# Attention sums over incoming edges: row chains replaced by scans over features turned in PSUM

## The chip, the cores and the metric

The kernel runs on one core of a Trainium2 chip. The core has TensorE (PE, with its weight load PEld), VectorE (DVE), ScalarE (ACT), GpSimd (POOL), SyncE (SP) and 16 DMA engines; SBUF and PSUM are its memories. The metric is device time in microseconds (us).

## The reference

A graph layer with an MLP and then two attention layers run over 12,500 nodes of 256 features and 200,000 edges, which come sorted by destination. The change touches only the two attention layers, 4 heads of 64 features in the first and 1 head of 256 in the second:

```python
h = (x @ W).reshape(n, heads, -1)
al_s = jnp.einsum('nhf,hf->nh', h, a_src)
al_d = jnp.einsum('nhf,hf->nh', h, a_dst)
e = jax.nn.leaky_relu(al_s[src] + al_d[dst], NEG_SLOPE)
m = jax.lax.stop_gradient(jax.ops.segment_max(e, dst, num_segments=n))
ex = jnp.exp(e - m[dst])
denom = jax.ops.segment_sum(ex, dst, num_segments=n)
alpha = ex / (denom[dst] + 1e-16)
out = jax.ops.segment_sum(h[src] * alpha[:, :, None], dst, num_segments=n)
```

So for every edge the features of its source node are fetched, weighted with an exponential and summed over the edges of one destination.

## The kernel before

The program is one sequence of stages with a barrier between them: `edge_chains` and `node_mlp` (the first layer), `attention` for layer 1, `close_first`, `attention` for layer 2, `close_last`. `attention` is written once and called for both layers, with H = 4 and H = 1.

In `attention` the edges lie on 128 partitions, each with a run of EA = 1563 consecutive edges, so that one "row" k holds one edge per partition. A row in SBUF is W = 256 + 2H wide: the source node's features, then H source scores (later the weights), then H places for running maxima. Rows are taken in groups, one of 23, 54 of 28 and then 14, 7 and 7 (`TAPER`), in four slots of the tile `rows`.

Each engine runs its own queue in written order, and semaphores tie them together. GpSimd issues one indirect gather per row from `table` into `rows` (L154); before the first gather of a group it waits until the slot's last use is stored (`stored`) and chained (`chained`). VectorE waits for a group's gathers and runs `maxima`: z (L247, source plus destination score), the leaky maximum (L248), running maxima forward into `fw` (L252) and back into `rows` (L254), the exponents `zm` (L256) and the carry's exponent `fa` (L258). ScalarE makes weights and carry factor by Exp (L193, L196). Then the features are multiplied by the weights: in layer 1 VectorE does 43% of the rows, four at a time (`weigh`, L267), ScalarE the rest (L201); in layer 2 ScalarE does all. `chain_rows` on VectorE then adds row after row: row k becomes row k - 1 times `same` plus row k (L297), where `same` is 1 if the destination goes on and 0 if it changes; `carry` brings in the group before (L272, or L275 to L279). SP stores a chained group to `sums` (L139). At the stage's head `prepare` (layer 1 only, L217 to L233) makes `same` and `off` in the last slot's memory, and `destination_scores` spreads the destination's scores by H scans over 1563 (L241). At its end the partial sums that cross partitions are put right: GpSimd's gather into `fix` (L160) waits for all stores.

## Time and profile before

| what | value |
|---|---|
| median of three runs | 6230.92 us (6225.48 to 6267.72) |
| profiled execution, its own time | 6230.0 us |
| span from first to last instruction in it | 6227.2 us |
| gathers of layer 1, first to last | 1614.9 to 3685.2 us |
| gathers of layer 2, first to last | 4041.8 to 6023.9 us |

The profiled execution is within 1 us of the median, and its span leaves 2.8 us outside. Times in the rows are from the span's start. Busy time counts what an engine executes, not what it waits for; a wait is shown ahead of the instruction that it delayed, with what ended it.

### The profile page before, as it was taken

The numbers are of one execution on the slowest core, as the hardware profiler recorded it, in microseconds if no ns is written. First come the engines' busy times: TensorE is split into PE (matmuls) and PEld (weight loads), VectorE is DVE, ScalarE is ACT, GpSimd is POOL, SyncE is SP. The second block draws the span as 40 slices with busy tenths as digits, with TensorE's granted clock in tenths as the row PEclk, the third lists the DMA queues.
The fourth block names the chain that finished last, engine by engine and source line by source line (L and its number), as shares of the span: only waits on it lengthen the run. The fifth ranks groups of instructions, "written<-read, shape, count | busy, mean of one in ns | idle before, by whom it ended". The sixth has DMA issues, their size and how long they took to land. (4 is left out here: it accounts for less than half of the span.)

```text
span 6227.2 us, 42385 instructions
## 1 busy us (share of the span) xinstructions
PE 1522.4 (24%) x7221; PEld 1232.9 (20%) x7221; DVE 3555.2 (57%) x9177; ACT 2369.5 (38%) x7344; POOL 3975.2 (64%) x3933
## 2 busy tenths in 40 slices
PE   5777699999200000000000005500000000000000
PEld 4555588888200000000000004400000000000000
DVE  8999577777455555555555564434444434444345
ACT  7995222222244444444444433322323323233230
POOL 1330344444577777777777757577777777777766
PEclk9999899999655555555555557755555555555555
DMA  9999533333366665666555655456666665666658
GB/s 337 374 368 361 174 123 121 124 116 122 120 201 204 217 205 198 201 210 214 200 199 200 216 179 150 113 178 216 200 218 205 204 219 199 213 210 199 222 204 299
DMA packets 355603, 1281.80 MB, mean 206 GB/s; under 512 B 82833, under 2 KB 175057, under 8 KB 328369
## 3 DMA queue, kind: packets, MB, share of 16 engines
q1 hardware_dynamic: 165104, 755.82, 32.6%
q0 software_dynamic: 180224, 471.12, 25.8%
q10 hardware_dynamic: 10048, 52.70, 2.1%
q14 instruction: 190, 1.55, 0.1%
q8 instruction: 37, 0.61, 0.0%
HBM read 676.19 MB, written 603.14 MB: 205 GB/s over the span
## 5 line engine op out<-in xcount | busy, mean ns | idle before, releaser
L154 POOL DMA_INDIRECT rows<-table_d,k_src x3126 | 3100.6, 992 | 952.2 <-issue 921.4
L297 DVE SCALAR_TENSOR_TENSOR rows<-rows,k_same 128x260 f32<-128x260 f32 (+1 forms) x3010 | 1507.4, 501 | 320.2 <-ACT rows L201 4.1
L201 ACT ACTIVATE rows<-rows 128x64 f32<-128x64 f32 (+1 forms) x5127 | 1486.3, 382 | 0.1
L193 ACT ACTIVATE rows<-zm 128x28 f32<-128x28 f32 (+4 forms) x116 | 31.6, 272 | 2579.9 <-DVE zm L256 2579.9
L172 PE MATMUL pB<-diag,k_ones 128*128 128x512 f32 (+1 forms) x4 | 2.9, 820 | 4088.4 <-DVE diag L307 4088.4
L247 DVE TENSOR_TENSOR z<-rows,ad 128x28 f32<-128x28 f32 (+4 forms) x116 | 27.6, 238 | 1628.3 <-DMA rows<-table_d,k_src 1628.3
L172 PEld LDWEIGHTS pB<-diag,k_ones 128*128 128x128 f32 x4 | 1.0, 312 | 4089.1 <-DVE diag L307 4089.1
L1075 POOL DMA_INDIRECT lone_ea<-in_ea,k_gather x196 | 204.7, 1044 | 444.4 <-DVE mid_feat L1288 369.4
L700 PE MATMUL pH<-hT_pre,w1h 128*128 128x256 f32 x1568 | 409.8, 418 | 136.5 <-ACT hT_pre L578 122.8
L1174 PE MATMUL pM<-w,hid 128*128 128x256 f32 x1568 | 361.5, 384 | 1.9 <-issue 1.1
L700 PEld LDWEIGHTS pH<-hT_pre,w1h 128*128 128x128 f32 x1568 | 319.7, 210 | 212.0 <-ACT hT_pre L578 141.3
L1118 PE MATMUL pM<-fT,w1e 128*128 128x256 f32 x1568 | 361.6, 384 | 0.0
L644 POOL DMA_INDIRECT dst_rows<-in_dst,full_i x98 | 145.7, 1487 | 308.4 <-DVE full_i L759 280.5
L1174 PEld LDWEIGHTS pM<-w,hid 128*128 128x128 f32 x1568 | 295.4, 191 | 56.8 <-ACT hid L1186 16.0
L1118 PEld LDWEIGHTS pM<-fT,w1e 128*128 128x128 f32 x1568 | 291.7, 191 | 52.7 <-issue 16.6
L1419 POOL DMA_INDIRECT acc_c<-sums_d,k_gather x196 | 221.3, 1129 | 67.9 <-issue 57.8
L890 DVE SCALAR_TENSOR_TENSOR run<-run,joins,duo 128x96 f32<-128x96 f32 x783 | 243.8, 311 | 3.4 <-DMA rows_d<-run 2.5
L890 DVE SCALAR_TENSOR_TENSOR run<-run,parts_off,duo 128x96 f32<-128x96 f32 x783 | 243.7, 311 | 0.0
L1190 ACT ACTIVATE root<-var 128x2 f32<-128x2 f32 x98 | 19.9, 203 | 573.8 <-DVE var L1247 573.8
L267 DVE TENSOR_TENSOR rows<-rows 128x1024 f32<-128x1024 f32 x168 | 196.0, 1221 | 13.0 <-ACT rows L193 13.0
L1186 ACT ACTIVATE hid<-hid 128x512 f32<-128x512 f32 x196 | 122.7, 626 | 147.9 <-DVE hid L1312 146.1
L867 DVE TENSOR_TENSOR duo<-ea 128x768 f32<-128x768 f32 x196 | 178.3, 951 | 0.1
(245 smaller groups left out, 3354.7 us busy)
## 6 DMA issues: line engine op xcount, KB each, us to landing
sums_d<-rows SPq DMA_DIRECT2D x54, 3696.0 KB, 12.4
sums_d<-rows SPq DMA_DIRECT2D x54, 3612.0 KB, 12.0
ea<-in_ea SPq DMA_DIRECT2D x98, 768.0 KB, 8.7
rows_d<-run SPq DMA_DIRECT2D x97, 768.0 KB, 7.2
pre_d<-pre ACTq DMA_DIRECT2D x49, 1024.0 KB
pre_in<-pre_d SPq DMA_DIRECT2D x49, 1024.0 KB, 4.9
rows<-table_d,k_src POOLq DMA_INDIRECT x3126, 2.9
hrow_c<-table_d SPq DMA_DIRECT2D x98, 256.0 KB, 4.4
```

Source lines behind the costliest of these rows:

```text
L154: p.indirect_dma_start(out=rows[:, g.slot, k, :], out_offset=None, in_=table, in_offset=bass.IndirectOffsetOnAxis(ap=keep["src"][:, e:e + ...
L201: ins = a.activation(part, part, ACT.Copy, scale=here[:, k, XF + h:XF + h + 1])
L267: v.tensor_tensor(part, part, by, ALU.mult).then_inc(weighed_dve, 1)
L297: v.scalar_tensor_tensor(out=to, in0=here[:, k - 1, 0:V], scalar=keep["same"][:, e:e + 1], in1=to, op0=ALU.mult, op1=ALU.add).then_inc(cha ...
L644: g.indirect_dma_start(out=rows[:, b % 2, q, :], out_offset=None, in_=tiles_of("dst"), in_offset=bass.IndirectOffsetOnAxis(ap=full_i[:, b ...
L700: mm = pe.matmul(pH[k % 4][:, 0:N2], w1h[:, i, k * P:(k + 1) * P], hT[:, n % 2, i, :], start=(i == 0), stop=(i == 1))
L867: v.tensor_tensor(duo[:, g % 2, m, :, :], ea[:, g % BUFS, 0:G:2, :], ea[:, g % BUFS, 1:G:2, :], op).then_inc(paired, 1)
L890: v.scalar_tensor_tensor(out=run[:, g % BUFS, k, m, :], in0=before, scalar=by[:, e:e + 1], in1=duo[:, g % 2, m, k, :], op0=op0, op1=op1).t ...
L1075: g.indirect_dma_start(out=lone_ea[:, n % 2, t, i, :], out_offset=None, in_=io["ea"], in_offset=bass.IndirectOffsetOnAxis(ap=keep["gather" ...
L1118: mm = pe.matmul(pM1[kk][:, h * N2:(h + 1) * N2], w1e[:, i, cols], fT[:, at.par, i, :], start=False, stop=(i == 1), skip_group_check=True)
L1174: mm = pe.matmul(pM2[:, t * XF:(t + 1) * XF], hid[:, at.par, k, t * P:(t + 1) * P], w2[:, k, :], start=(k == 0), stop=(k == HC - 1), skip_ ...
L1419: g.indirect_dma_start(out=self.acc[:, n // PER % 2, j % self.CH, :], out_offset=None, in_=self.rows, in_offset=bass.IndirectOffsetOnAxis( ...
```

## The change

Groups are now 23 rows each, 68 per layer (EA = 1564), without a taper, in three slots. The features are treated in four quarters (`PARTS`) of 64 (`PD`). For each quarter VectorE multiplies the group's rows by their weights and writes the product turned, feature by feature with the 23 rows of a feature next to each other, into a PSUM tile `turned` of 64 x 24 (`turn`); the 24th place, ahead of a feature's rows, takes the sum so far times the carry factor. One scan over the 1536 elements (`add_up`) then does for 64 features what the row chain did: state times `mask` plus `turned`, into `totals` in SBUF. The mask holds `same` once per feature and 0 in the 24th place; ScalarE writes it a group ahead (`spread_mask`). ScalarE copies `totals` back into `rows`, turned again, and no longer multiplies features. Leaky scores, forward maxima and weights lie in PSUM. The weights are summed by scans of their own (`sum_weights`). `Chain.mark` counts an instruction without waiting for it.

The core of the diff:

```diff
 BIG = 1e30
 LN_EPS = 1e-5
 PAD_NODE = 1 << 20
-GROUP = 28
-TAPER = (14, 7, 7)
-SLOTS = 4
+GROUP = 23
+SLOTS = 3
...
-        self.EA = -(-edges // P)
+        self.EA = -(-edges // (GROUP * P)) * GROUP
...
-        body = self.EA - sum(TAPER)
-        sizes = [body % GROUP] * (body % GROUP > 0) + [GROUP] * (body // GROUP) + list(TAPER)
-        self.groups = []
-        for n, size in enumerate(sizes):
-            self.groups.append(Group(n, sum(sizes[:n]), size, sizes))
+        self.groups = [Group(n) for n in range(self.EA // GROUP)]
...
-    def __init__(self, n, first, size, sizes):
-        self.n, self.first, self.size, self.end = n, first, size, first + size
+    def __init__(self, n):
+        self.n, self.first, self.end = n, n * GROUP, (n + 1) * GROUP
         self.slot, self.use = n % SLOTS, n // SLOTS
-        self.landed = 16 * sum(sizes[n % SLOTS:n + 1:SLOTS])
+        self.landed = 16 * GROUP * (self.use + 1)
...
-    def __call__(self, ins):
+    def mark(self, ins):
         ins.then_inc(self.sem, 1)
         self.n += 1
+        return self.n
+
+    def wait(self):
         self.eng.wait_ge(self.sem, self.n)
+
+    def __call__(self, ins):
+        self.mark(ins)
+        self.wait()
...
-    by_vector = [0 if H == 1 else 4 * max(1, round(0.43 * g.size / 4)) for g in groups]
-    by_scalar = [g.size - n for g, n in zip(groups, by_vector)]
...
         z = sb("z_", [P, GROUP, H])
...
-        fw = sb("fw_", [P, H, GROUP])
...
-        before = sb("before_", [P, V])
+        carried_w = sb("carried_w_", [P, H])
+        totals = sb("totals_", [P, PARTS, PD, 1 + GROUP])
+        mask = sb("mask_", [P, 2, PD, 1 + GROUP])
...
-        pB, pT, pO = pb("pB_"), pb("pT_"), pb("pO_")
+        turned = [pb(f"turned{i}_", 3 * 512) for i in range(2)]
+        pB, pT = pb("pB_"), pb("pT_")
+        pO = turned[0][:, 0:512]
+        leaky = pB[:, 0:GROUP * H].rearrange("p (k h) -> p k h", h=H)
+        fw = pB[:, P:P + H * GROUP].rearrange("p (h k) -> p h k", h=H)
+        weights = pT[:, 0:GROUP * H].rearrange("p (k h) -> p k h", h=H)
...
-                sp.wait_ge(chained, g.end - 1)
+                sp.wait_ge(rowed, PARTS * (g.n + 1))
                 sp.dma_start(outv[:, g.first * W:g.end * W],
-                             rows[:, g.slot, 0:g.size, :].rearrange("p k w -> p (k w)")).then_inc(stored[g.slot], 16)
+                             rows[:, g.slot, :, :].rearrange("p k w -> p (k w)")).then_inc(stored[g.slot], 16)
...
                     p.wait_ge(stored[g.slot], 16 * g.use)
-                    p.wait_ge(chained, groups[g.n - SLOTS].end)
-                for k in range(g.size):
+                    p.wait_ge(moved, g.n - SLOTS + 1)
+                for k in range(GROUP):
...
-            pe.wait_ge(chained, EA - 1)
-            ends = rows[:, last.slot, last.size - 1, :]
+            pe.wait_ge(rowed, PARTS * len(groups))
+            ends = rows[:, last.slot, GROUP - 1, :]
...
+            def spread_mask(g):
+                if g.n > 1:
+                    a.wait_ge(summed, PARTS * (g.n - 1))
+                held = keep["same"][:, g.first:g.end].unsqueeze(1).to_broadcast([P, PD, GROUP])
+                a.activation(mask[:, g.n % 2, :, 1:], held, ACT.Copy).then_inc(masked, 1)
+
+            if layer == 1:
+                a.wait_ge(prepared, 1)
+            spread_mask(groups[0])
             for g in groups:
-                here = rows[:, g.slot, 0:g.size, :]
                 a.wait_ge(zm_ready, g.n + 1)
-                a.activation(here[:, :, XF:V], zm[:, 0:g.size, :], ACT.Exp).then_inc(w_ready, 1)
+                a.activation(weights, zm[:, :, :], ACT.Exp).then_inc(w_ready, 1)
                 if g.n:
                     a.wait_ge(fa_ready, g.n)
                     a.activation(fade[:, :], fa[:, :], ACT.Exp).then_inc(fade_ready, 1)
-                a.wait_ge(w_ready, g.n + 1)
-                for k in range(by_vector[g.n], g.size):
-                    for h in range(H):
-                        part = here[:, k, h * D:(h + 1) * D]
-                        ins = a.activation(part, part, ACT.Copy, scale=here[:, k, XF + h:XF + h + 1])
-                    ins.then_inc(weighed_act, 1)
+                if g is not last:
+                    spread_mask(groups[g.n + 1])
+                for q in range(PARTS):
+                    a.wait_ge(summed, PARTS * g.n + q + 1)
+                    a.activation(rows[:, g.slot, :, q * PD:(q + 1) * PD],
+                                 totals[:, q, :, 1:].rearrange("p d k -> p k d"), ACT.Copy).then_inc(rowed, 1)
...
+            def before(g):
+                return rows[:, groups[g.n - 1].slot, GROUP - 1, :]
+
             def maxima(g):
-                here, n = rows[:, g.slot, 0:g.size, :], g.size
-                prev = rows[:, groups[g.n - 1].slot, groups[g.n - 1].size - 1, :]
+                here, off = rows[:, g.slot, :, :], keep["off"]
                 v.wait_ge(gath_in[g.slot], g.landed)
-                link(v.tensor_tensor(z[:, 0:n, :], here[:, :, XF:V], ad[:, g.first:g.end, :], ALU.add))
-                link(v.scalar_tensor_tensor(out=z[:, 0:n, :], in0=z[:, 0:n, :], scalar=0.2, in1=z[:, 0:n, :],
-                                            op0=ALU.mult, op1=ALU.max))
+                link(v.tensor_tensor(z[:, :, :], here[:, :, XF:V], ad[:, g.first:g.end, :], ALU.add))
+                link(v.scalar_tensor_tensor(out=leaky, in0=z[:, :, :], scalar=0.2, in1=z[:, :, :], op0=ALU.mult, op1=ALU.max))
                 for h in range(H):
-                    start = prev[:, V + h:V + h + 1] if g.n else -BIG
-                    link(v.tensor_tensor_scan(fw[:, h, 0:n], keep["off"][:, g.first:g.end], z[:, 0:n, h], start, ALU.add, ALU.max))
+                    start = before(g)[:, V + h:V + h + 1] if g.n else -BIG
+                    link.mark(v.tensor_tensor_scan(fw[:, h, :], off[:, g.first:g.end], leaky[:, :, h], start, ALU.add, ALU.max))
+                link.wait()
                 for h in range(H):
-                    link(v.tensor_tensor_scan(here[:, ::-1, V + h], keep["off"][:, g.first + 1:g.end + 1][:, ::-1],
-                                              fw[:, h, 0:n][:, ::-1], -BIG, ALU.add, ALU.max))
-                v.tensor_tensor(zm[:, 0:n, :], z[:, 0:n, :], here[:, :, V:W], ALU.subtract).then_inc(zm_ready, 1)
+                    link.mark(v.tensor_tensor_scan(here[:, ::-1, V + h], off[:, g.first + 1:g.end + 1][:, ::-1],
+                                                   fw[:, h, ::-1], -BIG, ALU.add, ALU.max))
+                link.wait()
+                v.tensor_tensor(zm[:, :, :], leaky, here[:, :, V:W], ALU.subtract).then_inc(zm_ready, 1)
                 if g.n:
-                    v.scalar_tensor_tensor(out=fa[:, :], in0=prev[:, V:W], scalar=keep["off"][:, g.first:g.first + 1],
+                    v.scalar_tensor_tensor(out=fa[:, :], in0=before(g)[:, V:W], scalar=off[:, g.first:g.first + 1],
                                            in1=here[:, 0, V:W], op0=ALU.add, op1=ALU.subtract).then_inc(fa_ready, 1)
 
-            def weigh(g):
-                here = rows[:, g.slot, 0:g.size, :]
+            def sum_weights(g):
+                here = rows[:, g.slot, :, :]
                 v.wait_ge(w_ready, g.n + 1)
-                for k in range(0, by_vector[g.n], 4):
-                    part = here[:, k:k + 4, 0:XF].rearrange("p k (h d) -> p k h d", h=H)
-                    by = here[:, k:k + 4, XF:V].unsqueeze(3).to_broadcast([P, 4, H, D])
-                    v.tensor_tensor(part, part, by, ALU.mult).then_inc(weighed_dve, 1)
-
-            def carry(g, prev, to):
...
-            def chain_rows(g):
...
+                if g.n:
+                    v.wait_ge(fade_ready, g.n)
+                    link(v.tensor_tensor(carried_w[:, :], before(g)[:, XF:V], fade[:, :], ALU.mult))
+                    v.sem_inc(moved, 1)
+                for h in range(H):
+                    start = carried_w[:, h:h + 1] if g.n else 0.0
+                    link.mark(v.tensor_tensor_scan(here[:, :, XF + h], keep["same"][:, g.first:g.end], weights[:, :, h],
+                                                   start, ALU.mult, ALU.add))
+
+            def turn(g, q):
+                h = q * H // PARTS
+                into = turned[q % 2][:, :].rearrange("p (d k) -> p d k", k=1 + GROUP)
+                if g.n:
+                    link.mark(v.tensor_scalar(into[:, :, 0], totals[:, q, :, GROUP], fade[:, h:h + 1], None, ALU.mult))
+                else:
+                    link.mark(v.memset(into[:, :, 0], 0.0))
+                return link.mark(v.tensor_tensor(into[:, :, 1:].rearrange("p d k -> p k d"), rows[:, g.slot, :, q * PD:(q + 1) * PD],
+                                                 weights[:, :, h:h + 1].to_broadcast([P, GROUP, PD]), ALU.mult))
+
+            def add_up(g, q, at):
+                v.wait_ge(vec, at)
+                if not q:
+                    v.wait_ge(masked, g.n + 1)
+                if g.n:
+                    v.wait_ge(rowed, PARTS * (g.n - 1) + q + 1)
+                v.tensor_tensor_scan(totals[:, q, :, :].rearrange("p d k -> p (d k)"), mask[:, g.n % 2, :, :].rearrange("p d k -> p (d k)"),
+                                     turned[q % 2][:, :], 0.0, ALU.mult, ALU.add).then_inc(summed, 1)
+
+            def running_sums(g):
+                ready_at = [turn(g, 0), turn(g, 1)]
+                for q in range(PARTS):
+                    add_up(g, q, ready_at[q])
+                    if q + 2 < PARTS:
+                        v.wait_ge(summed, PARTS * g.n + q + 1)
+                        ready_at.append(turn(g, q + 2))
 
...
-                weigh(g)
-                chain_rows(g)
+                                    rows[:, g.slot, GROUP - 1, V:W].unsqueeze(2).to_broadcast([P, H, P]), ALU.mult).then_inc(tops_ready, 1)
+                sum_weights(g)
+                running_sums(g)
```

The queue of VectorE in layer 1, one full group before (`rows` are the gathered rows; scans are listed as SCALAR_TENSOR_TENSOR in these listings):

```order
L247 TENSOR_TENSOR z<-rows,ad 128x112
L248 SCALAR_TENSOR_TENSOR z<-z 128x112
L252 SCALAR_TENSOR_TENSOR fw<-k_off,rows,z 128x28 x4
L254 SCALAR_TENSOR_TENSOR rows<-k_off,fw 128x28 x4
L256 TENSOR_TENSOR zm<-z,rows 128x112
L258 SCALAR_TENSOR_TENSOR fa<-rows,k_off 128x4
L267 TENSOR_TENSOR rows<-rows 128x4x256 x3
L275 TENSOR_TENSOR before<-rows,fade 128x256
L278 TENSOR_TENSOR before<-rows,fade 128x4
L279 TENSOR_TENSOR rows<-rows,before 128x260
L297 SCALAR_TENSOR_TENSOR rows<-rows,k_same 128x260 x27
```

Each group thus ends in a chain of one instruction per row; none of this stands in the queue any more but the maxima. From the weight scans to the end of a group the queue of VectorE in the changed kernel reads (`turned_1` stands for both PSUM tiles, `pT` holds the weights):

```order
L289 SCALAR_TENSOR_TENSOR rows<-k_same,carried_w,pT 128x23 x4
L296 TENSOR_SCALAR turned_1<-totals,fade 128x64
L299 TENSOR_TENSOR turned_1<-rows,pT 128x23x64
L296 TENSOR_SCALAR turned_1<-totals,fade 128x64
L299 TENSOR_TENSOR turned_1<-rows,pT 128x23x64
L308 SCALAR_TENSOR_TENSOR totals<-mask,turned_1 128x1536
L296 TENSOR_SCALAR turned_1<-totals,fade 128x64
L299 TENSOR_TENSOR turned_1<-rows,pT 128x23x64
L308 SCALAR_TENSOR_TENSOR totals<-mask,turned_1 128x1536
L296 TENSOR_SCALAR turned_1<-totals,fade 128x64
L299 TENSOR_TENSOR turned_1<-rows,pT 128x23x64
L308 SCALAR_TENSOR_TENSOR totals<-mask,turned_1 128x1536 x2
```

The three products in SBUF and 27 chain steps gave way to four carry columns, four turned products and four long scans, the first two products ahead of the first scan.

The queue of ScalarE from the start of layer 1, before:

```order
L193 ACTIVATE rows<-zm 128x23x4
L201 ACTIVATE rows<-rows 128x64 x60
L193 ACTIVATE rows<-zm 128x28x4
L196 ACTIVATE fade<-fa 128x4
L201 ACTIVATE rows<-rows 128x64 x64
```

The multiplications L201 fill most of that queue. In the changed kernel it begins so, where `pT` holds the weights and `k_same` the mask of one element per row:

```order
L202 ACTIVATE mask<-k_same 128x64x23
L209 ACT_TABLE_LOAD
L209 ACTIVATE pT<-zm 128x92
L202 ACTIVATE mask<-k_same 128x64x23
L217 ACTIVATE rows<-totals 128x23x64 x4
L209 ACTIVATE pT<-zm 128x92
L212 ACTIVATE fade<-fa 128x4
```

The 60 to 64 multiplications of a group went, and the mask of the next group stands ahead of the four copies of this one.

## Rows read from the trace of the kernel before

**Rows 1.** The page: busy us (share of the span) and instructions per engine.

```profile
PE 1522.4 (24%) x7221; PEld 1232.9 (20%) x7221; DVE 3555.2 (57%) x9177; ACT 2369.5 (38%) x7344; POOL 3975.2 (64%) x3933
```

**Rows 2.** Stretches of gathers, layer 1 and 2: us, busy us (instructions) per engine, rates.

```profile
1614.90:3685.20 2070.30, 0.79 (x2) 0.50 (x2) 1172.37 (x2493) 862.92 (x3625) 1594.43 (x1563) 0.50 0.60 203
...
4041.80:6023.90 1982.10, 0.00 (x0) 0.00 (x0) 842.07 (x1891) 640.32 (x1663) 1506.17 (x1563) 0.50 0.62 207
```

**Rows 3.** Gathers L154, layer 1 and 2: ns min/median/max, first and last start.

```profile
L154 POOL DMA_INDIRECT rows<-table_d,k_src x1563: 942/946/3704, 1614.9 to 3684.2; - x196
...
L154 POOL DMA_INDIRECT rows<-table_d,k_src x1563: 942/946/3336, 4041.8 to 6022.8; - x196
```

**Rows 4.** Timeline, one group of layer 1: start us, us, engine, line, operation.

```profile
3658.21 0.28 DVE L247 TENSOR_TENSOR z<-rows,ad 128x112 f32<-128x112 f32 x1 [12.93 <-DMA rows<-table_d,k_src]
...
3661.77 3.50 DVE L267 TENSOR_TENSOR rows<-rows 128x1024 f32<-128x1024 f32 x3 [0.23 <-ACT rows L193]
3662.96 1.98 POOL L154 DMA_INDIRECT rows<-table_d,k_src  x1 [0.30 <-issue]
```

**Rows 5.** Timeline, the head of layer 1.

```profile
1619.96 2.22 POOL L154 DMA_INDIRECT rows<-table_d,k_src  x1 [0.30 <-issue]
...
1622.02 3.41 DVE L221 TENSOR_TENSOR_SCAN rows<-k_same 128x1562 f32<-128x1562 f32 x1
1622.48 3.70 POOL L154 DMA_INDIRECT rows<-table_d,k_src  x1 [0.30 <-issue]
...
1630.29 13.77 DVE L241 TENSOR_TENSOR_SCAN ad<-k_same,ad 128x1563 f32<-128x1563 f32 x4
...
1641.66 3.15 POOL L154 DMA_INDIRECT rows<-table_d,k_src  x1 [0.30 <-issue]
```

**Rows 6.** Timeline, the node stage.

```profile
1203.28 1.26 POOL L1075 DMA_INDIRECT lone_ea<-in_ea,k_gather  x1 [0.30 <-issue]
1203.64 0.68 DVE L1317 TENSOR_TENSOR res<-x_rows,h_rows 128x512 f32<-128x512 f32 x1
...
1208.69 1.00 POOL L1090 DMA_INDIRECT first_d<-k_ald,k_first  x1 [0.30 <-issue]
1208.87 0.69 DVE L1312 TENSOR_TENSOR hid<-pM,pre_in 128x512 f32<-128x512 f32 x1 [0.92 <-PE pM L1118]
```

**Rows 7.** VectorE by shape, layer 1, then layer 2: busy us, mean ns, idle before.

```profile
L267 DVE TENSOR_TENSOR rows<-rows 128x1024 f32<-128x1024 f32 x168 | 196.0, 1221 | 13.0 <-ACT rows L193 13.0
...
L275 DVE TENSOR_TENSOR before<-rows,fade 128x256 f32<-128x256 f32 x57 | 23.9, 420 | 0.1
...
L241 DVE TENSOR_TENSOR_SCAN ad<-k_same,ad 128x1563 f32<-128x1563 f32 x4 | 13.7, 3416 | 0.1
...
L254 DVE TENSOR_TENSOR_SCAN rows<-k_off,fw 128x23 f32<-128x23 f32 x4 | 0.8, 208 | 0.1
...
L256 DVE TENSOR_TENSOR zm<-z,rows 128x28 f32<-128x28 f32 x54 | 11.4, 212 | 1.8
...
L248 DVE SCALAR_TENSOR_TENSOR z<-z 128x28 f32<-128x28 f32 x54 | 10.1, 187 | 1.9
...
L256 DVE TENSOR_TENSOR zm<-z,rows 128x7 f32<-128x7 f32 x2 | 0.3, 171 | 0.1
```

**Rows 8.** ScalarE by shape, layer 2.

```profile
L193 ACT ACTIVATE rows<-zm 128x28 f32<-128x28 f32 x54 | 13.7, 254 | 1292.9 <-DVE zm L256 1292.9
...
L193 ACT ACTIVATE rows<-zm 128x7 f32<-128x7 f32 x2 | 0.4, 214 | 11.7 <-DVE zm L256 11.7
```

**Rows 9.** Timeline, the fix gathers at the ends of layer 1 and 2.

```profile
3718.55 0.94 POOL L160 DMA_INDIRECT fix<-sums_d,k_head  x1 [33.38 <-DMA sums_d<-rows]
...
6039.49 0.94 POOL L160 DMA_INDIRECT fix<-sums_d,k_head  x1 [15.70 <-DMA sums_d<-rows]
```

**Rows 10.** The page: DMA issues, KB each, median us to landing.

```profile
sums_d<-rows SPq DMA_DIRECT2D x54, 3696.0 KB, 12.4
...
rows<-table_d,k_src POOLq DMA_INDIRECT x3126, 2.9
```

35 lines of the change are left out of this document (5 added, 30 removed).

## The prediction

> **What bounds the kernel now.** I read the engines' shares first: GpSimd is the busiest with 64%, VectorE has 57% [rows 1]. The reader is to see that no engine is full over the whole span, so the two attention stages, two thirds of it, are read by themselves. In the table of stretches GpSimd issues 1563 gathers in 2070.3 us in layer 1 and 1563 in 1982.1 us in layer 2; VectorE is busy for only 1172 and 842 us of these [rows 2]. GpSimd hardly waits in between: 2070.3 less 1594.4 busy leaves 475.9, 0.304 us ahead of each gather, and in layer 2 it is the same 475.9. VectorE waits for gathers (12.93 us ahead of one group) [rows 4]. So the rate of gather issue is the bound, and VectorE and ScalarE matter where they touch it.
>
> They do touch it. The median gather takes 0.946 us in both layers [rows 3]; 1563 at that are 1478.6 us. Layer 1 holds 115.8 us more, layer 2 27.6. The timeline shows where: a gather that began beside three 1.22 us products took 1.98 us [rows 4], and beside the long scans in the stage's head single gathers took 3.70 and 3.15 us [rows 5]. What these VectorE operations share is two tensor inputs in SBUF. In the node stage a gather that met the 0.68 us sum L1317, both inputs in SBUF, took 1.26 us, while an indirect transfer beside the 0.69 us sum L1312, which is as large but reads one input from PSUM, took 1.00 [rows 6]. So I take it that a VectorE operation with two SBUF inputs holds up the descriptors of a gather, and that one with a single SBUF input doesn't.
>
> **The change, part by part.** *Removed:* the products L267 and the row chain L297, both with two SBUF inputs. In their place come the product into `turned` (one input is `weights`, in PSUM), the scans (mask in SBUF, `turned` in PSUM) and maxima that work on `leaky` and `fw` in PSUM. Still with two SBUF inputs are the first sum z, the leaky maximum, `fa` and `carried_w`, all under 0.3 us; I cost them at nothing and at 0.3 us a group, 20 us a layer, as the upper end. The preparation and the destination scores stay: in layer 1 seven gathers from 2.22 to 3.70 us at 1619.96 to 1641.66 hold 13.9 us over the median [rows 5], in layer 2 one of 3.336 holds 2.4 [rows 3]. What goes is 115.8 - 13.9 = 101.9 and 27.6 - 2.4 = 25.2, together **127 us**.
>
> *Added on GpSimd:* 68 groups of 23 are 1564 rows, one gather more per layer at 0.946 + 0.304 = 1.25 us: **2.5 us**.
>
> *VectorE per group.* This must stay under GpSimd's 23 x 1.25 = 28.75 us, or VectorE becomes the bound. A tensor product of 1024 takes 1.221 us and one of 256 0.42 [rows 7], 1.043 ns per element, so one of 23 x 64 = 1472 takes 1.221 + 448 x 1.043 ns = 1.69 us, and the 64-element carry column 0.22. A scan of 1563 took 3.416 us [rows 7]; 1536 are 3.36. Reading an input from PSUM adds nothing: L1312 took 0.69 us, L1317 0.68 [rows 6]. Four of each are 4 x (1.69 + 0.22 + 3.36) = 21.1 us. Before them come maxima and exponentials, 3.56 us from z to the first product at 28 rows in layer 1 [rows 4], then `carried_w` and four weight scans of 0.21 us [rows 7], about 1.05. Sum: **25.7 us** in layer 1. Layer 2 has one scan where layer 1 has four, nine fewer at 0.21: 23.8. So VectorE has 3.0 and 5.0 us to spare per group and goes on waiting for gathers; all of its new work is hidden under them. If the cover goes, each microsecond over 28.75 costs 68 us in its layer.
>
> The unknown is the product's write, which steps 96 bytes from one PSUM element to the next: no row of before shows that. The bounds are the contiguous 1.69 us and the nearest row with a step, zm L256 of layer 2, which reads one element per gathered row: 0.212 us for 28 against 0.171 for 7, 1.95 ns each, where the contiguous L248 needs 0.187 for 28 [rows 7]. At that rate a product takes 0.171 + 1465 x 1.95 ns = 3.03 us, 5.4 more per group. I take 1.69: the stepped row is an SBUF read, this is a PSUM write with contiguous reads. The 3.03 is a rival below.
>
> *ScalarE per group:* exponentials, one mask of 1472 and four turns back. Its stepped write L193 took 0.254 for 28 and 0.214 for 7 [rows 8], 1.9 ns each, so a 1472-element copy costs at most 3.0 us; five are 15 of 28.75. Behind the last copy of a group ScalarE's queue holds the next group's Exp, which VectorE needs about 3 us after that group's z. z itself comes 3 us after the last scan, so the copy is over by then.
>
> *Waits and slots.* VectorE's scans now wait for ScalarE's mask and for the copy of the same quarter of the group before; behind them in its queue stand the next product and the next group's maxima. Both were issued a group earlier, so I cost them at nothing; without that cover a scan would wait one copy, 3.0 us. SP's store now waits for the fourth copy, and GpSimd for that store. With three slots group n's gathers wait for the store of n - 3. That group's gathers end at 0, VectorE is through at 29, ScalarE at 31, the store at 42 (a store of 3696 KB lands after 12.4 us [rows 10], so 10.2 for 3036); GpSimd comes to the slot at 57.5. There are 15 us to spare.
>
> *The end.* The tapered groups of 14, 7 and 7 go. In layer 1 the last gather ends at 3685.2 and the fix gather, which needs every store, starts at 3718.55, 33.4 us on; in layer 2 it is 15.7 [rows 3, 9]. Now the last group has 23 rows: landing 2.9 [rows 10], VectorE 25.7 and 0.7 for the diagonal, the last copy 2, store and issue 10.8, sum 42.1: **+8.7 us**. In layer 2: 2.9 + 23.8 + 0.3 + 2 + 10.8 = 39.8: **+24.1 us**.
>
> Sum: -127.1 + 2.5 + 8.7 + 24.1 = -91.8. The profiled execution took 6230.0 us, 0.9 under the median of the runs shown, so the forecast is **6138 us**. Note that layer 2 by itself gains nothing: its 25 us go into the end. The case's own range: 40 us up for the short two-input operations; 10 down for the two ends, since neighbouring operations overlap (three L267 in 3.50 us instead of 3.66 [rows 4]), and 16 for the head's stretches, which hang on which gather meets which scan: 6112 to 6178.
>
> **Rivals.** *The stepped write is slow.* Then VectorE takes 31.1 us per group in layer 1 and becomes the bound; in layer 2 29.2, just over. Layer 1: the first z at about 1660 (23 gathers, 13.9 of head, landing), 68 x 31.1 = 2115, then 14.4 for diagonal, copy and store: the fix starts at 3790 where it started at 3718.55, +71. Layer 2: first z at about 4076, 68 x 29.2 = 1986, 14.0: 6076 against 6039.5, +37. Together 6230 + 108 = **6338 us**, slower by 1.7%. It decides from 28.75 us per group on: 3.05 us over 4 x 1472 elements, 0.52 ns more for each. For it speaks that ScalarE's and VectorE's stepped accesses both show about 1.9 ns [rows 7, 8]; against it that those are in SBUF.
> The Trainium skill has a rule that speaks for this rival ("SBUF — State Buffer", section "Door 1: The DMA port swizzle"): SBUF is read in lines of 16 bytes and PSUM in lines of 8, each access that moves to a new line pays, and patterns that aren't contiguous in PSUM slow matmuls much. The SBUF half agrees with the 1.95 ns above; that VectorE pays it on a PSUM write, no row shows. By that rule the time would be this rival's 6338, without it 6138.
>
> *The gain is partly eaten.* The write costs something in between (VectorE near 28.75 to 30 in layer 1), or the short two-input operations stretch more than I allow: half of the 127 is lost, about **6200 us**, within 1%.
>
> *One SBUF input is enough.* If the scans hold up gathers as those of the head did, each of 8 x 68 scans stretches one gather by 3.15 - 0.95 = 2.2 us: 1197 us more, **7335**. The L1312 row speaks against it [rows 6]; only its 0.69 us are shorter than the 3.36.
>
> **How the numbers follow.** A measurement of this kernel can tell about 1% from no change, 62 us. Forecast 0.56, of which 0.50 is faster by over 1% and 0.06 within; slow write 0.24, of which 0.16 is slower by over 1% (its low end shares the middle) and 0.08 within; partly eaten 0.16, 0.06 of it faster, 0.09 within, 0.01 slower; one input enough 0.04, slower. So faster 0.56, same 0.23, slower 0.21. The forecast's own 6112 to 6178 would hold too little, so the range goes up past the slow write's 6338: 6110 to 6345.
>
> **What would show it.** Right: gathers at 0.95 us beside scans and products, a mean gather under 0.96 in both layers; products near 1.69 and scans near 3.36 us; z still waiting for gathers in every group; gather stretches of about 1969 and 1958 us; fix gathers some 42 and 40 us behind the last gather. Wrong: products near 3 us and GpSimd idle until a store (slow write), or gathers of 2 to 3 us through the groups (one input enough). A store that GpSimd waits for while VectorE idles would show the three slots too few; by the 15 us above it shouldn't come.

## The result, and the profile after

The changed kernel takes 6145.8 us in the median against 6245.8 for the kernel before on the same chip: ratio **0.983, 95% interval 0.980 to 0.986**. The median counts all ten executions; two of them, at 6817.5 and 8042.2 us, lay far above the other eight (6124.7 to 6167.9, median 6130.1) and are left out of the ratio. The profiled execution took 6133.3 us, its span 6130.2, which is 97.0 less than before; the forecast was 6138, or 91.8 less.

Executions of all kernels here, whatever the change, spread over some 30 to 45 us, much of it in the stages ahead of the attention (the first gather stands at about 1615 us in one profile and at 1649 in another of the same kernel). So where a few tens of microseconds count, I also give the **attention time** of a profile: from the first gather to the fix gather, both layers added, which leaves those stages out. Before it is 2103.6 + 1997.7 = 4101.3 us; in the changed kernel 2008.9 + 1996.0 = 4004.9. Some spread is left in it: layer 2 before took 1997.7 us, and 2004.6 in an experiment that leaves its instructions as they are.

The page's busy time and instructions per engine, which answer to [rows 1]:

```profile
PE 1521.0 (25%) x7221; PEld 1232.7 (20%) x7221; DVE 4658.2 (76%) x8059; ACT 3168.3 (52%) x2937; POOL 3852.2 (63%) x3935
```

VectorE is busy for 1103 us more than before and ScalarE for 799 more, with fewer instructions; GpSimd for 123 less with two more. The kernel that loads its engines more is the faster one. The two stretches of gathers, busy us (instructions) of PE, PEld, VectorE, ScalarE and GpSimd, then rates, against [rows 2]:

```profile
1615.60:3584.50 1968.90, 0.80 (x2) 0.50 (x2) 1608.20 (x1960) 1145.54 (x470) 1492.62 (x1564) 0.50 0.64 214
3947.90:5905.60 1957.70, 0.00 (x0) 0.00 (x0) 1495.30 (x1340) 1141.20 (x468) 1481.49 (x1564) 0.50 0.63 208
```

The gathers themselves (ns min/median/max, first and last start), against [rows 3], and their busy time in both layers together, before and after:

```profile
L162 POOL DMA_INDIRECT rows<-table_d,k_src x1564: 942/946/3703, 1615.6 to 3583.4; - x196
...
L162 POOL DMA_INDIRECT rows<-table_d,k_src x1564: 942/946/3870, 3947.9 to 5904.6; - x196
```

```profile
L154 POOL DMA_INDIRECT rows<-table_d,k_src x3126 | 3100.6, 992 | 952.2 <-issue 921.4 <-DVE rows L297 30.8
...
L162 POOL DMA_INDIRECT rows<-table_d,k_src x3128 | 2974.1, 951 | 952.8 <-issue 952.8
```

The median is the 946 ns of before. 1564 at that are 1479.5 us, so GpSimd's busy time holds 13.1 us over the median in layer 1 (115.8 before) and 2.0 in layer 2 (27.6 before). A group of layer 1 on the timeline (start us, us, engine, line, operation, and in brackets the wait ahead), against [rows 4]:

```profile
2522.38 0.25 DVE L265 TENSOR_TENSOR z<-rows,ad 128x92 f32<-128x92 f32 x1 [4.27 <-DMA rows<-table_d,k_src]
...
2525.95 0.36 DVE L296 TENSOR_SCALAR turned<-totals,fade 128x64 f32<-128x64 f32 x1
...
2528.08 1.69 DVE L299 TENSOR_TENSOR turned<-rows,pT 128x1472 f32<-128x1472 f32 x1
2528.41 0.95 POOL L162 DMA_INDIRECT rows<-table_d,k_src  x1 [0.30 <-issue]
...
2529.68 3.35 DVE L308 TENSOR_TENSOR_SCAN totals<-mask,turned 128x1536 f32<-128x1536 f32 x1
2530.91 0.95 POOL L162 DMA_INDIRECT rows<-table_d,k_src  x1 [0.30 <-issue]
...
2540.20 6.59 DVE L308 TENSOR_TENSOR_SCAN totals<-mask,turned 128x1536 f32<-128x1536 f32 x2
...
2543.58 7.62 ACT L217 ACTIVATE rows<-totals 128x1472 f32<-128x1472 f32 x2 [1.39 <-DVE totals L308]
...
2551.22 0.25 DVE L265 TENSOR_TENSOR z<-rows,ad 128x92 f32<-128x92 f32 x1 [4.43 <-DMA rows<-table_d,k_src]
```

Gathers that start in the middle of a product or a scan take 0.95 us, and VectorE still waits for gathers at z, in 135 of the 136 groups. I put each gather to the VectorE instruction that it overlaps longest, and call it stretched when it takes over 45 ns more than the 942 of the shortest: 1489 fall to scans and 785 to products, and none of these is stretched. What is left over the median stands at the heads of the layers, where the scans still have two SBUF inputs (seven gathers in layer 1, one in layer 2). VectorE's and ScalarE's new instructions by shape (busy us, mean ns, idle before), in the place of [rows 7, 8]:

```profile
L308 DVE TENSOR_TENSOR_SCAN totals<-mask,turned 128x1536 f32<-128x1536 f32 x544 | 1806.3, 3341 | 0.0
L299 DVE TENSOR_TENSOR turned<-rows,pT 128x1472 f32<-128x1472 f32 x544 | 916.2, 1684 | 0.0
...
L296 DVE TENSOR_SCALAR turned<-totals,fade 128x64 f32<-128x64 f32 x536 | 197.3, 368 | 9.6
...
L217 ACT ACTIVATE rows<-totals 128x1472 f32<-128x1472 f32 x544 | 2088.9, 3863 | 1273.3 <-DVE totals L308 1273.3
L202 ACT ACTIVATE mask<-k_same 128x1472 f32<-128x1472 f32 x136 | 196.6, 1446 | 43.8 <-DVEq L250 32.8 <-PEq L61 11.0
```

The product and the scan are as forecast, the carry column and ScalarE's copy are not. The ends of the layers on the timeline, against [rows 9]:

```profile
3583.38 0.95 POOL L162 DMA_INDIRECT rows<-table_d,k_src  x1 [0.30 <-issue]
3586.19 0.26 DVE L265 TENSOR_TENSOR z<-rows,ad 128x92 f32<-128x92 f32 x1 [4.17 <-DMA rows<-table_d,k_src]
...
3604.15 6.59 DVE L308 TENSOR_TENSOR_SCAN totals<-mask,turned 128x1536 f32<-128x1536 f32 x2
3607.53 7.62 ACT L217 ACTIVATE rows<-totals 128x1472 f32<-128x1472 f32 x2 [1.39 <-DVE totals L308]
...
3624.49 0.94 POOL L168 DMA_INDIRECT fix<-sums_d,k_head  x1 [40.17 <-issue]
...
5943.95 0.94 POOL L168 DMA_INDIRECT fix<-sums_d,k_head  x1 [38.43 <-issue]
```

From the last gather's end (3584.33) the 40.17 us are 1.86 to z, 24.55 on VectorE, 4.41 for the last copy and 9.34 for store and issue (the profile puts this wait down to "issue", but GpSimd has nothing else to do until the store has landed).

### The profile page after: what moved, and what is told of

The parts are those of the page before. It is cut to its first block and busy times, and to the rows that moved or that the text cites. A ratio compares the mean times of both kernels' runs of the same rounds, so it can differ in the third digit from the quotient of the medians.

```text
span 6130.2 us, 34527 instructions
## 1 busy us (share of the span) xinstructions
PE 1521.0 (25%) x7221; PEld 1232.7 (20%) x7221; DVE 4658.2 (76%) x8059; ACT 3168.3 (52%) x2937; POOL 3852.2 (63%) x3935
## 5 line engine op out<-in xcount | busy, mean ns | idle before, releaser
L162 POOL DMA_INDIRECT rows<-table_d,k_src x3128 | 2974.1, 951 | 952.8 <-issue 952.8
L217 ACT ACTIVATE rows<-totals 128x1472 f32<-128x1472 f32 x544 | 2088.9, 3863 | 1273.3 <-DVE totals L308 1273.3
L308 DVE TENSOR_TENSOR_SCAN totals<-mask,turned 128x1536 f32<-128x1536 f32 x544 | 1806.3, 3341 | 0.0
L299 DVE TENSOR_TENSOR turned<-rows,pT 128x1472 f32<-128x1472 f32 x544 | 916.2, 1684 | 0.0
L265 DVE TENSOR_TENSOR z<-rows,ad 128x92 f32<-128x92 f32 (+1 forms) x136 | 30.5, 224 | 716.3 <-DMA rows<-table_d,k_src 716.3
L209 ACT ACTIVATE pT<-zm 128x92 f32<-128x92 f32 (+1 forms) x136 | 30.1, 222 | 378.1 <-DVE zm L275 378.1
L202 ACT ACTIVATE mask<-k_same 128x1472 f32<-128x1472 f32 x136 | 196.6, 1446 | 43.8 <-DVEq L250 32.8
L296 DVE TENSOR_SCALAR turned<-totals,fade 128x64 f32<-128x64 f32 x536 | 197.3, 368 | 9.6
## 6 DMA issues: line engine op xcount, KB each, us to landing
sums_d<-rows SPq DMA_DIRECT2D x68, 3036.0 KB, 10.6
```

Source lines behind the costliest of these rows:

```text
L162: p.indirect_dma_start(out=rows[:, g.slot, k, :], out_offset=None, in_=table, in_offset=bass.IndirectOffsetOnAxis(ap=keep["src"][:, e:e + ...
L202: a.activation(mask[:, g.n % 2, :, 1:], held, ACT.Copy).then_inc(masked, 1)
L217: a.activation(rows[:, g.slot, :, q * PD:(q + 1) * PD], totals[:, q, :, 1:].rearrange("p d k -> p k d"), ACT.Copy).then_inc(rowed, 1)
L296: link.mark(v.tensor_scalar(into[:, :, 0], totals[:, q, :, GROUP], fade[:, h:h + 1], None, ALU.mult))
L299: return link.mark(v.tensor_tensor(into[:, :, 1:].rearrange("p d k -> p k d"), rows[:, g.slot, :, q * PD:(q + 1) * PD], weights[:, :, h:h ...
L308: v.tensor_tensor_scan(totals[:, q, :, :].rearrange("p d k -> p (d k)"), mask[:, g.n % 2, :, :].rearrange("p d k -> p (d k)"), turned[q % ...
```

## Experiments

Theory: a VectorE operation whose two tensor inputs both lie in SBUF holds up the gather that meets it. Rivals: the work itself (number, size, destination of VectorE's instructions) does it, or the three slots and the shape of the queue make the gain.

**The weights in SBUF.** The weights' tile of the changed kernel moves from PSUM to SBUF, all else stays:

```diff
-        weights = pT[:, 0:GROUP * H].rearrange("p (k h) -> p k h", h=H)
+        weights = sb("weights_", [P, GROUP, H])
...
-                a.activation(weights, zm[:, :, :], ACT.Exp).then_inc(w_ready, 1)
+                a.activation(weights[:, :, :], zm[:, :, :], ACT.Exp).then_inc(w_ready, 1)
```

> The changed kernel with the weights in SBUF instead of PSUM, so that the four products of a group (1.68 us each) read two inputs from SBUF; nothing else differs. Theory (a VectorE operation with two SBUF inputs holds up gathers): before, 3.5 us of such products cost 89 us in 55 groups, 1.6 us a group, 0.46 us for each microsecond of them; here 6.7 us a group cost about 3.1 us in each of 136 groups, 420 us, so about 6550 us (6450 if half, 6850 if each product stretches a gather by 1.3 us), and gathers of 1.5 to 2.5 us beside products and 0.95 beside scans. Rival (the gain came from fewer instructions and semaphores): no change, 6133 us.

Measured: 6765.2 us, ratio 1.085 (1.077 to 1.092), well over the 6550 expected and near the 6850 for a gather held by every product. The gathers as a group, and a product with a gather that met it:

```profile
L162 POOL DMA_INDIRECT rows<-table_d,k_src x3128 | 3574.2, 1143 | 952.8 <-issue 952.8
```

```profile
2534.95 1.69 DVE L299 TENSOR_TENSOR turned<-rows,weights 128x1472 f32<-128x1472 f32 x1
2535.41 2.04 POOL L162 DMA_INDIRECT rows<-table_d,k_src  x1 [0.30 <-issue]
...
2538.43 3.35 DVE L308 TENSOR_TENSOR_SCAN totals<-mask,turned 128x1536 f32<-128x1536 f32 x1
2539.64 0.94 POOL L162 DMA_INDIRECT rows<-table_d,k_src  x1 [0.30 <-issue]
```

The product takes as long as in the changed kernel, but the gather beside it 2.04 us instead of 0.95. The group's 3574.2 us are 600.1 more than the changed kernel's 2974.1, or 1.10 us for each of 544 products. In the groups 542 gathers are stretched and every one of them overlaps a product; the 127 that overlap a product unstretched had all begun before it. The same instructions in the same order are now 8% slower than before: the rival of fewer instructions falls.

**The turned products in SBUF.** Now the scans get two SBUF inputs and the products keep one:

```diff
-        turned = [pb(f"turned{i}_", 3 * 512) for i in range(2)]
-        pB, pT = pb("pB_"), pb("pT_")
-        pO = turned[0][:, 0:512]
+        turned = [sb(f"turned{i}_", [P, 3 * 512]) for i in range(2)]
+        pB, pT, pO = pb("pB_"), pb("pT_"), pb("pO_")
```

> The changed kernel with the turned tile in SBUF instead of PSUM, so that the four scans of a group (3.34 us each) read two inputs from SBUF and the products write with a step into SBUF. Theory: each scan stretches one gather by 2.2 us, as the scans of the head do; 8 x 68 scans make 1197 us, so about 7330 us (7000 to 7600). The product shows whether a stepped write is slow in SBUF: 1.68 us if not, about 3.0 if it pays as the stepped reads do. Rival (fewer instructions): 6133 us, or about 6300 if the stepped write makes VectorE the bound.

Measured: 7314.0 us, ratio 1.173 (1.165 to 1.181). The products and the gathers as groups, then a product and a scan with their gathers:

```profile
L298 DVE TENSOR_TENSOR turned<-rows,pT 128x1472 f32<-128x1472 f32 x544 | 2068.3, 3814 | 0.4
...
L161 POOL DMA_INDIRECT rows<-table_d,k_src x3128 | 4106.8, 1313 | 952.8 <-issue 952.8
```

```profile
2516.31 3.82 DVE L298 TENSOR_TENSOR turned<-rows,pT 128x1472 f32<-128x1472 f32 x1
2517.28 0.95 POOL L161 DMA_INDIRECT rows<-table_d,k_src  x1 [0.30 <-issue]
...
2523.66 3.33 DVE L307 TENSOR_TENSOR_SCAN totals<-mask,turned 128x1536 f32<-128x1536 f32 x1
2524.79 2.97 POOL L161 DMA_INDIRECT rows<-table_d,k_src  x1 [0.30 <-issue]
```

The roles are exchanged: beside the product, which now writes to SBUF and lasts 3.82 us, gathers take 0.95; beside the scan 2.97. So neither the destination nor the length matters without a second SBUF input, and as the product of the run before wrote into PSUM, two reads from SBUF are enough without a write there. The gathers hold 1132.7 us more than the changed kernel's, 2.08 per scan.

**The kernel before with PSUM weights.** If the theory holds, the kernel before can have the layer-1 products' part of the gain without scans over features, slots or groups of the change. A second Exp writes the weights into PSUM, and the products L267 read them there:

```diff
+        weights = pT[:, 0:GROUP * H].rearrange("p (k h) -> p k h", h=H)
...
+                a.activation(weights[:, 0:g.size, :], zm[:, 0:g.size, :], ACT.Exp).then_inc(w_ready, 1)
                 a.activation(here[:, :, XF:V], zm[:, 0:g.size, :], ACT.Exp).then_inc(w_ready, 1)
...
-                a.wait_ge(w_ready, g.n + 1)
+                a.wait_ge(w_ready, 2 * (g.n + 1))
...
-                v.wait_ge(w_ready, g.n + 1)
+                v.wait_ge(w_ready, 2 * (g.n + 1))
...
-                    by = here[:, k:k + 4, XF:V].unsqueeze(3).to_broadcast([P, 4, H, D])
+                    by = weights[:, k:k + 4, :].unsqueeze(3).to_broadcast([P, 4, H, D])
```

> The kernel before with the weights written by a second Exp into PSUM as well, and the product L267 reading its weights there: the same 168 products of the same size, one input in PSUM. Theory (one SBUF input leaves the gathers alone): the products' stretch, some 76 to 89 us, goes: ratio about 0.987, some 6141 to 6155 us, products as long as before (1.22 us), gathers beside them at 0.95. Rival (the wide product itself, or the write into rows, holds up the gathers): gathers beside it still 1.2 to 2 us, 6230 us. The chain L297 still has two SBUF inputs.

Measured: 6153.2 us, ratio 0.985 (0.982 to 0.988). The gathers and products as groups, then three products with gathers:

```profile
L155 POOL DMA_INDIRECT rows<-table_d,k_src x3126 | 3012.3, 964 | 952.2 <-issue 922.6 <-DVE rows L299 29.5
...
L269 DVE TENSOR_TENSOR rows<-rows,pT 128x1024 f32<-128x1024 f32 x168 | 195.2, 1216 | 23.5 <-ACT rows L195 23.5
```

```profile
3572.13 3.48 DVE L269 TENSOR_TENSOR rows<-rows,pT 128x1024 f32<-128x1024 f32 x3 [0.41 <-ACT rows L195]
...
3572.26 0.94 POOL L155 DMA_INDIRECT rows<-table_d,k_src  x1 [0.30 <-issue]
3573.51 0.94 POOL L155 DMA_INDIRECT rows<-table_d,k_src  x1 [0.30 <-issue]
```

168 products of the same size in the same places, one input moved: the gathers lose 88.3 us (3100.6 before), against 88.9 that I count beside L267 in the trace of before. The attention time is 4015.4, 85.9 less. This is the cleanest test of the mechanism, since the rest of the kernel stood still but for the waits, which now count both Exps.

**The kernel before with all products on ScalarE.** One line:

```diff
-    by_vector = [0 if H == 1 else 4 * max(1, round(0.43 * g.size / 4)) for g in groups]
+    by_vector = [0 for g in groups]
```

> The kernel before with by_vector = 0 in layer 1 too: ScalarE does all products of features and weights, so the 168 wide products L267 with two SBUF inputs are gone; the row chain L297 (two SBUF inputs, 0.4 us each) stays. Theory (VectorE operations with two SBUF inputs hold up gathers): of layer 1's 115.8 us of stretch 13.9 are the head's; the chain's share is at most layer 2's 25, so about 76 us of L267's go: ratio about 0.988, some 6155 us, gathers of layer 1 at a mean near layer 2's 0.964, and up to 5 us more at layer 1's end. ScalarE then has 28 x 4 x 0.24 = 27 us per group of 35, so it isn't the bound. Rival (the number of instructions or ScalarE's load is what costs): ScalarE gets 2688 instructions more, no gain or a loss, 6230 us or more, gathers unchanged.

Measured: 6216.8 us, ratio 0.992 (0.989 to 0.995), less than expected. In the attention time 48.3 us are gained (4053.0). The gathers as a group, and the fix gather of layer 1:

```profile
L154 POOL DMA_INDIRECT rows<-table_d,k_src x3126 | 3038.0, 972 | 952.2 <-issue 935.5 <-DVE rows L297 16.5 <-DMA sums_d<-rows 0.3
```

```profile
3699.32 0.94 POOL L160 DMA_INDIRECT fix<-sums_d,k_head  x1 [46.65 <-DMA sums_d<-rows]
```

The products' 88.9 us are gone, but the gathers lost only 62.6 (3100.6 to 3038.0). In layer 1 the gathers beside the row chain L297, by the same count and over the shortest gather, went from 60 stretched by 13.0 us in all to 380 stretched by 34.6. The chain there now follows ScalarE row by row (it waits 665 us for L201, where it waited 0.9 before), so its short steps meet more gathers than when they ran back to back. Layer 2, whose instructions are the same in both kernels, went from 103 stretched by 26.7 us to 131 by 32.1 and took 6.9 us longer; that much comes without a change. Layer 1's end is 13.3 us longer (46.65 against 33.38), where I expected up to 5. Direction right, size 28 us off: the chain in layer 1 took 21.6 back, which I hadn't priced, its end 13.3 and layer 2 the 6.9, while the products gave 13 more than the 76 I had expected.

**Two slots.**

```diff
-SLOTS = 3
+SLOTS = 2
```

> The changed kernel with two slots instead of three. The waiting sum says that a slot comes free 42 us after its group's last gather in layer 1 and 40 in layer 2 (landing, VectorE, last copy, store), and then takes 28.75 us to fill: 71 and 69 us for two groups instead of 57.5, so +460 and +400 us, about 6990 us. The rival, that the store is hidden with two slots as well: 6133 us.

Measured: 7434.2 us, ratio 1.192 (1.184 to 1.200), so worse than expected, and not for the reason given. GpSimd's waits, and one group:

```profile
L162 POOL DMA_INDIRECT rows<-table_d,k_src x3128 | 2973.1, 950 | 2239.9 <-DVEq L286 1273.6 <-issue 956.8 <-DMA sums_d<-rows 9.4
```

```profile
2510.30 0.25 DVE L265 TENSOR_TENSOR z<-rows,ad 128x92 f32<-128x92 f32 x1 [14.74 <-DMA rows<-table_d,k_src]
...
2512.93 0.16 DVE L285 TENSOR_TENSOR carried_w<-rows,fade 128x4 f32<-128x4 f32 x1 [0.38 <-ACT fade L212]
...
2513.93 0.94 POOL L162 DMA_INDIRECT rows<-table_d,k_src  x1 [10.73 <-DVEq L286]
...
2539.16 0.32 SPq L147 DMA_DIRECT2D sums_d<-rows  x1
...
2549.47 0.26 DVE L265 TENSOR_TENSOR z<-rows,ad 128x92 f32<-128x92 f32 x1 [14.75 <-DMA rows<-table_d,k_src]
```

Not the store but `moved` is late (9.4 us against 1273.6): with two slots a group's gathers may start only when VectorE has used the last row that stood in their slot (`carried_w`), which it does in its work on the group before, and that needs the group before landed. Gathers and landing then follow one another: 39.2 us from z to z, of which 28.75 are gathers, 3.63 the way from z to the next gather, and the rest the landing, which now takes 7 us where it took 2 to 3. The store issued at 2539.16 runs beside the last gathers; that it slows them is likely, but wasn't tried.

**The head's scans over PSUM.** In the changed kernel `destination_scores` copies its input into the PSUM tiles first:

```diff
+                B = 3 * 512
                 for h in range(H):
-                    link(v.tensor_tensor_scan(ad[:, :, h], keep["same"][:, :], ad[:, :, h], 0.0, ALU.mult, ALU.add))
+                    held = turned[h % 2][:, 0:B]
+                    link(v.tensor_copy(held, ad[:, 0:B, h]))
+                    link(v.tensor_tensor_scan(ad[:, 0:B, h], keep["same"][:, 0:B], held, 0.0, ALU.mult, ALU.add))
+                    link(v.tensor_tensor_scan(ad[:, B:EA, h], keep["same"][:, B:EA], ad[:, B:EA, h], ad[:, B - 1:B, h], ALU.mult, ALU.add))
```

> The changed kernel with the scans of the destination scores reading their second input from PSUM (a copy of 1536 values ahead of each scan, the last 28 by a short scan in SBUF). Theory: the gathers that were 3.1 to 3.5 us beside these scans become 0.95, 9 us less in layer 1 and 2 to 3 in layer 2, so about 6121 us by the profile, too little for the timing to tell. Rival (a scan holds gathers by its length, whatever its inputs): the gathers stay at 3.1 to 3.5 us, 6133 us.

Measured: 6137.6 us, ratio 0.984 (0.975 to 0.993), no difference that the times can tell. The gathers can: 2961.6 us against 2974.1, 12.5 less. The group, and the head against [rows 5]:

```profile
L162 POOL DMA_INDIRECT rows<-table_d,k_src x3128 | 2961.6, 947 | 952.7 <-issue 952.7
```

```profile
1665.20 2.88 DVE L259 COPY turned<-ad 128x1536 f32<-128x1536 f32 x1
1668.11 3.35 DVE L260 TENSOR_TENSOR_SCAN ad<-k_same,turned 128x1536 f32<-128x1536 f32 x1
...
1668.23 0.95 POOL L162 DMA_INDIRECT rows<-table_d,k_src  x1 [0.30 <-issue]
```

The gather that begins beside this scan takes 0.95 us, where the one in [rows 5] took 3.15.

**A ring in PSUM.** These results point to a version that keeps the kernel before (row chain, taper, four slots) and lets ScalarE write every product into one of six PSUM banks, so that the chain has one SBUF input. Its core:

```diff
+                    if e >= RING:
+                        a.wait_ge(chained, e - RING + 1)
-                        part = here[:, k, h * D:(h + 1) * D]
-                        ins = a.activation(part, part, ACT.Copy, scale=here[:, k, XF + h:XF + h + 1])
+                        ins = a.activation(ring[e % RING][:, h * D:(h + 1) * D], here[:, k, h * D:(h + 1) * D], ACT.Copy,
+                                           scale=weights[:, k, h:h + 1])
...
-                        v.scalar_tensor_tensor(out=to, in0=here[:, k - 1, 0:V], scalar=keep["same"][:, e:e + 1], in1=to,
+                        v.scalar_tensor_tensor(out=to, in0=here[:, k - 1, 0:XF], scalar=keep["same"][:, e:e + 1], in1=part,
```

> A version that keeps the row chain, the taper and four slots of the kernel before, but gives the chain one SBUF input: ScalarE writes every product of features and weights into a ring of six PSUM banks, the chain's step adds the bank to the row before, and the weights are summed by scans of their own from a tile in SBUF of 92 to 112 elements. Theory: the 127 us of stretch go as in the changed kernel, but its two longer ends (20 to 33 us) and the extra gather row (2.5) don't come: -127 plus 5 to 9 for ScalarE's 0.96 us per row in layer 1's last groups: about 6110 us, ratio 0.981, mean gather 0.951. Rival: ScalarE's products (27 us of 35 per group, now tied to the chain through six banks) or the ends take the gain: 6150 us or more, with z no longer waiting for gathers.

Measured: 6118.9 us, ratio 0.981 (0.978 to 0.984). The gathers and the ends of both layers:

```profile
L159 POOL DMA_INDIRECT rows<-table_d,k_src x3126 | 2973.3, 951 | 952.2 <-issue 936.3 <-DVE rows L303 15.5 <-DVE rows L288 0.3
```

```profile
3631.29 0.94 POOL L165 DMA_INDIRECT fix<-sums_d,k_head  x1 [47.43 <-DMA sums_d<-rows]
...
5921.28 0.94 POOL L165 DMA_INDIRECT fix<-sums_d,k_head  x1 [17.28 <-DMA sums_d<-rows]
```

The stretch is gone as in the changed kernel; no gather beside the chain's steps is stretched any more. Layer 2 ends in 17.3 us instead of 38.4; layer 1's end is 14 us longer than before, not 5 to 9. The attention time is 3989.6, 15.3 under the changed kernel's.

**The ring with the head's scans over PSUM.** Both ideas together, 512 values at a time:

```diff
-                    link(v.tensor_tensor_scan(ad[:, :, h], keep["same"][:, :], ad[:, :, h], 0.0, ALU.mult, ALU.add))
+                    for i, lo in enumerate(range(0, EA, 512)):
+                        hi = min(lo + 512, EA)
+                        start = ad[:, lo - 1:lo, h] if lo else 0.0
+                        held = ring[i][:, 0:hi - lo]
+                        link(v.tensor_copy(held, ad[:, lo:hi, h]))
+                        link(v.tensor_tensor_scan(ad[:, lo:hi, h], keep["same"][:, lo:hi], held, start, ALU.mult, ALU.add))
```

> The ring version with the destination scores' scans reading PSUM copies of 512 values at a time, so that the head of a layer holds no scan over two SBUF inputs but the preparation's. Theory: the head's gathers beside these scans (12 us in layer 1, 2 to 3 in layer 2) come down to 0.95: 10 to 14 us under the ring version, about 6098. Rival (the head is bound by something else): no difference to the ring version within 3 us of gather stretch.

Measured: 6137.2 us, ratio 0.983 (0.980 to 0.985): not under the ring version's time, though its gathers are 9.5 us less (2963.8 against 2973.3) and its span 6107.8 against 6109.4. To tell these three apart they ran once more on one chip.

> The changed kernel once more, beside the ring versions on the same chip, since their differences (some 20 us, 0.3%) are under what two separate comparisons with the kernel before can tell. Expected: ratio 0.983 to 0.985 to the kernel before, gather stretches of 1969 and 1958 us, fix gathers 40 and 38 us behind the last gather.

> The ring version once more. If the shorter ends (20 to 24 us) and one gather less per layer make its lead, it is 20 us (0.3%) under the changed kernel, ratio about 0.980. Rival: the lead was the state of the stages outside the attention, and the two have the same median within 10 us.

> The ring version with the destination scores' scans over PSUM once more. Its gathers were 9.5 us less than the ring version's, its time in the first comparison 18 us more. Theory: those 18 us were the spread of the stages outside the attention, and this time it is within 10 us of the ring version or under it. Rival: the copies through PSUM delay the head, and it is again 10 to 20 us above.

| version | ratio to before, this comparison | attention time, this profile | attention time, earlier profile |
|---|---|---|---|
| changed kernel | 0.982 (0.978 to 0.985) | 4004.8 | 4004.9 |
| ring | 0.982 (0.979 to 0.985) | 3994.6 | 3989.6 |
| ring, head over PSUM | 0.978 (0.975 to 0.982) | 3982.1 | 3979.7 |

Medians: 6149.3, 6149.6 and 6121.1 us. The ring's lead of 20 us over the changed kernel, as expected, did not show in the times. In the attention time of the two profiles it is 10 and 15 us, not far above the 7 by which an unchanged layer differed, and with the head 23 and 25. In layer 2 of the last version no gather of 1563 takes longer than 977 ns:

```profile
L159 POOL DMA_INDIRECT rows<-table_d,k_src x1563: 942/947/977, 3946.7 to 5901.7; - x196
```

So the last version has the lowest median of the study and the shortest attention; that it is faster than the changed kernel as a whole (0.3 to 0.5%) the times don't settle, since the intervals overlap.

## Why the prediction held, point by point

- **The bound and the stretch (-127.1).** Shown. Over the median, layer 1 lost 115.8 - 13.1 = 102.7 us and layer 2 27.6 - 2.0 = 25.6, together 128.3. That a second SBUF input is the cause was argued from two node-stage rows [rows 6]; the two placements in SBUF and the PSUM weights in the kernel before show it. The two placements keep the same instructions in the same order (only the product's length changed, in one of them); the third adds one Exp per group. The rest of the stretch stands at the head, as forecast (13.9 and 2.4 there, 13.1 and 2.0 measured).
- **The upper end for short two-input operations** (20 us a layer) wasn't used: no gather beside z or `carried_w` is stretched.
- **VectorE per group (25.7).** 24.4 from z at 2522.38 to the last scan's end at 2546.79. Product 1.684 for 1.69, scan 3.341 for 3.36. The carry column was mis-sized: 0.368 for 0.22, taken from a 256-element product that reads its features without a step, while the column reads its 64 sums from SBUF with one of 96 bytes; that this step makes the difference is likely, as the large product's write with it shows none, but wasn't tried alone. Neighbours that overlap by some 0.1 us hide that miss: from the first carry column (2525.95) on it is 20.8, where the sum had 21.1. The remaining 1.0 us is on the way from z to there, 3.57 us for 3.56 + 1.05; the maxima now cover 23 rows instead of 28 and their scans no longer wait for one another, and which of the two counts more isn't separated.
- **The write into PSUM.** Priced at its contiguous end, and that is what it took. The rival of the slow write (3.03 us, 6338) falls, and nothing of the cost per line that the prediction set beside it shows on this PSUM write. Into SBUF, with the same 96-byte step, the product does pay: 3.814 us, more than the rival's 3.03.
- **ScalarE per group.** The bound "at most 3.0 us" for a copy failed: 3.863. It came from a stepped write of 28 elements, while this copy reads with the step: 3863 / 1472 = 2.62 ns per element where I had 1.9. ScalarE thus needs 17.3 us of 28.75 instead of 15, and the last copy ends at 2551.20, just as the next z starts (2551.22). "The copy is over by then" failed narrowly: in 59 of the 67 groups of layer 1 that have a next one the copy ends after that z, by at most 0.3 us. What covers it is that the next Exp comes 2.1 us after z.
- **Slots.** With three, GpSimd waits for nothing but its own issue (952.8 us over 3128 gathers, 0.305 each). For the store the 15 us hold (16.3): copies end at 2551.20, plus 10.6 to land is 2561.8, needed when two more groups are gathered, at 2520.6 + 57.5 = 2578.1. But the sum left out the wait that two slots showed to be the closer one there, `moved`: with three it is met at about 2525.3 and needed when the next group's gathers are through at 2549.4, 24 us later.
- **The ends (+8.7 and +24.1).** 40.17 - 33.38 = +6.8 and 38.43 - 15.70 = +22.7. Landing (1.9 for 2.9), VectorE (24.6 for 26.4) and store (9.3 for 10.8) were set too high, the last copy too low (4.4 for 2); they cancel to 2 us.
- **The sum.** -128.3 + 2.5 + 6.8 + 22.7 = -96.3 against 97.0 in the span. Layer 2 gained nothing worth telling (1997.7 to 1996.0), as said: 24 us less of gathering went into its end.
- **The other rivals.** Half of the gain eaten: no gather beside a product or a scan of the groups is stretched. One SBUF input enough (7335): that is close to what the kernel does when the scans have two, 7314, so the price per scan (2.2 us, measured 2.08) was close and its condition wrong.

## What to carry to other kernels

When gathers issued by GpSimd set the pace, look at the duration of single gathers against their median and at the VectorE operation beside them; if it has two SBUF inputs, move the smaller one to PSUM before restructuring anything (85.9 us of the 96 came in the kernel before by one Exp more per group). Count the cost at the end of a stage as carefully as in its middle: a longer last group took 30 of 128 us back here. Before taking a buffer away, list every semaphore on which its reuse depends, not just the longest.
